# Tidied attention slots, held third weights in the last network, and products without use in three gaps of TensorE

## What was changed

- `keep_busy` gives TensorE five fp32 products of 128x512 without use behind the aggregation of the second network and five behind its dense layers, and one in each of the first four slots of the attention; they go to a bank of PSUM that nothing reads at that time.
- In `l1_first`, the groups normalised on ScalarE are 0 to 10, 12 and 14 in place of 0 to 10.
- In the attention, the subtraction of the maximum moves from GpSimd to VectorE; the Exp function is called once in slot 1; the low half of q is made ahead of the statistics' aggregation.
- The last network: the first group's first aggregation, with its halves, moves to the slot before. The last dense product has the split third weights (`w3`, made once in the attention) as stationary operand, and the split activation `h2` as moving one, in three fp32r passes of 512 columns; its output is copied to `t3` and transposed back as a sixth step. The split of `h2` adds a subtraction for each of its four parts. LAST stands later in the slot.
- The last group's layer norm takes its root on ScalarE and a reciprocal on VectorE instead of a power on GpSimd.

```diff
@@ -741,6 +741,7 @@
                     l1.tensor(pe, k)
+                keep_busy(nc, m, 7, 5)
             @block.scalar
@@ -841,6 +842,12 @@
     last.then_inc(counted, 1)
+
+
+def keep_busy(nc, m, bank, n):
+
+    for _ in range(n):
+        nc.tensor.matmul(m.ps[:, bank, :], m.ident[:, :], whole(m, "L3W3", 0, 512), start=True, stop=True)
 def late(m, name, k, a=0, b=None):
@@ -911,7 +918,7 @@
     r.AHEAD, r.SLOTS = 4, NG + 2
-    ON_ACT = 11
+    ON_ACT = tuple(range(11)) + (12, 14)
     TURN_BANK = (5, 0, 0) + (1, 7) * 6 + (1,)
@@ -929,10 +936,11 @@
         if k < NG:
-            if k < ON_ACT:
-                pe.wait_ge(normed_a, k + 1)
+            on_act = len([g for g in ON_ACT if g <= k])
+            if k in ON_ACT:
+                pe.wait_ge(normed_a, on_act)
             else:
-                pe.wait_ge(normed_v, k + 1 - ON_ACT)
+                pe.wait_ge(normed_v, k + 1 - on_act)
             pe.wait_ge(gate_act, gates_all if k else gates_all - 4)
@@ -955,7 +963,7 @@
     def norm_a(act, g):
-        act.wait_ge(shifted, g + 1)
+        act.wait_ge(shifted, len([n for n in ON_ACT if n <= g]))
         for b, x in enumerate(group4(X[:, g, :])):
@@ -964,7 +972,7 @@
             copy(act, k)
-        if r.AHEAD <= k + 3 and k + 2 < ON_ACT:
+        if r.AHEAD <= k + 3 and k + 2 in ON_ACT:
             norm_a(act, k + 2)
@@ -1003,8 +1011,8 @@
             add(v, g)
-        if ON_ACT <= k + 2 < NG:
-            n = k + 2
+        n = k + 2
+        if ON_ACT[-2] - 1 <= n < NG and n not in ON_ACT:
             v.wait_ge(ready, n + 1)
@@ -1012,7 +1020,7 @@
             count(v, g)
-        if r.AHEAD <= g - 1 < ON_ACT:
+        if r.AHEAD <= g - 1 and g - 1 in ON_ACT:
             shift(v, g - 1)
@@ -1138,6 +1148,7 @@
         guard = sb("d_guard", [128, 1])
+        early = sb("d_early", [128, 1])
         X = m.X[:, :, :].rearrange("p (g b) d -> p g (b d)", b=GB)
@@ -1146,7 +1157,7 @@
         SUM_BANK, OUT_BANK = 6, 5
-        rooted0, inverse0, normed_v = [sem(f"d_{n}") for n in ("rooted0", "inverse0", "normed_v")]
+        rooted0, inverse0, normed_v, early_exp = [sem(f"d_{n}") for n in ("rooted0", "inverse0", "normed_v", "early_exp")]
         made, scaled, back, added, counted, gathered, guarded, ready, centred, normed, lowered_a, normed_a = [
@@ -1160,8 +1171,10 @@
         SOFT = (NG // 2 + 6, NG + 6)
-        l3_tensor, l3_scalar, l3_vector, l3_gpsimd, l3_sync, L3_DEPTH = l3(nc, m, ctx, out, added2)
+        w3, l3_first, l3_tensor, l3_scalar, l3_vector, l3_gpsimd, l3_sync, L3_DEPTH = l3(nc, m, ctx, over_V, out, added2)
         L3 = FIRST + NG + 2
+        SPLIT = FIRST + NG // 2 + 6
+        split = sem("f_split")
         SLOTS = L3 + NG + L3_DEPTH
@@ -1199,10 +1212,6 @@
                     for k in range(2):
-                        if i == SOFT[k] + 1:
-
-                            pool.wait_ge(soft, 5 * k + 3)
-                            nc.gpsimd.tensor_tensor(se[:, k, :], se[:, k, :], top[:, :], ALU.subtract).then_inc(lowered, 1)
                         if i == SOFT[k] + 3:
@@ -1253,6 +1262,8 @@
                         last.then_inc(back, 1)
+                        if i < 4:
+                            keep_busy(nc, m, 7, 1)
                     if live(j, 0):
@@ -1275,6 +1286,9 @@
                         last.then_inc(scored, 1)
+                    if i == L3 - 1:
+                        pe.wait_ge(attended, 2)
+                        l3_first[0](pe)
                     if live(j, 2):
@@ -1320,6 +1334,8 @@
                         nc.scalar.activation(mv[:, 0:GB, 1], mv[:, 0:GB, 1], ACT.Sqrt, bias=guard[:, 0:1]).then_inc(rooted0, 1)
+
+                        nc.scalar.activation(early[:, :], guard[:, :], ACT.Exp).then_inc(early_exp, 1)
                     if live(i, 6):
@@ -1349,6 +1365,8 @@
                         nc.scalar.activation(y[:, :], ps[:, SUM_BANK, :], ACT.Copy).then_inc(copied, 1)
+                    if i == L3 - 1:
+                        l3_first[1](act)
                     if i >= L3:
@@ -1376,6 +1394,8 @@
                                                      ALU.max).then_inc(soft, 1)
+                        v.wait_ge(soft, 5 * k + 3)
+                        nc.vector.tensor_tensor(e, e, top[:, :], ALU.subtract).then_inc(lowered, 1)
                     if step == 2:
@@ -1412,6 +1432,8 @@
                     j = i - FIRST
+                    if i == L3 - 1:
+                        l3_first[2](v)
                     if i >= L3:
@@ -1438,13 +1460,18 @@
                         take_lo(nc, V[:, LO, i - 4, :, :], qvp[:, :, V_, :], V[:, HI, i - 4, :, :]).then_inc(qvlo, 1)
+                    if live(i, 4):
+                        take_lo(nc, q[:, parity, LO, :, :], qvp[:, :, Q_, :], q[:, parity, HI, :, :]).then_inc(qvlo, 1)
                     if live(i, 1):
                         gather_rows(nc, v, mv, stats, i - 1, counted, gathered)
-                    if live(i, 4):
-                        take_lo(nc, q[:, parity, LO, :, :], qvp[:, :, Q_, :], q[:, parity, HI, :, :]).then_inc(qvlo, 1)
                     for k in range(2):
                         if i == SOFT[k] + 5:
                             softmax(k, 5)
+                    if i == SPLIT:
+                        w = whole(m, "L3W3", 0, 4 * 128)
+                        nc.vector.tensor_copy(w3[:, HI, :], w).then_inc(split, 1)
+                        v.wait_ge(split, 1)
+                        nc.vector.tensor_tensor(w3[:, LO, :], w, f32(w3[:, HI, :]), ALU.subtract).then_inc(split, 1)
                     if live(j, 0):
@@ -1478,7 +1505,7 @@
     return made
-def l3(nc, m, ctx, out, out_read):
+def l3(nc, m, ctx, over_V, out, out_read):
     def sb(name, shape, dt=F32):
@@ -1487,34 +1514,44 @@
         return ctx.enter_context(nc.semaphore(name))
-    ax, h1, a1, h2, s3, res = over_pre2(nc, [
+    ax, h1, a1, t3, s3, res, w3 = over_pre2(nc, [
         ("f_ax", [128, 2, GN], F32R), ("f_h1", [128, 2, GN], F32), ("f_a1", [128, 2, 2, GN], F32R),
-        ("f_h2", [128, 4, GN], F32), ("f_s3", [128, 2, GN], F32R), ("f_res", [128, 2, GN], F32)])
+        ("f_t3", [128, GN], F32), ("f_s3", [128, 2, GN], F32R), ("f_res", [128, 2, GN], F32),
+        ("f_w3", [128, 2, 4 * 128], F32R)])
+    h2 = nc.alloc_sbuf_tensor_at("f_h2", [128, 2, 4, GN], F32R, offset=over_V)
     stats = sb("f_stats", [128, B, 6])
     mv = sb("f_mv", [128, B, 2])
     power = sb("f_power", [128, GB])
+    guard = sb("f_guard", [128, 1])
+    early = sb("f_early", [128, 1])
+    rooted, inverse, early_root = [sem(f"f_{n}") for n in ("rooted", "inverse", "early_root")]
     X = m.X[:, :, :].rearrange("p (g b) d -> p g (b d)", b=GB)
     outd = out.rearrange("(g b) n d -> n g b d", b=GB)
     ps = m.ps
     last_prod, added, counted, gathered, guarded, ready, written, made = [sem(f"f_{n}") for n in (
         "last", "added", "counted", "gathered", "guarded", "ready", "written", "made")]
-    prod, hi, lo = [[sem(f"f_{n}{s}") for s in range(5)] for n in ("prod", "hi", "lo")]
+    prod, hi, lo = [[sem(f"f_{n}{s}") for s in range(6)] for n in ("prod", "hi", "lo")]
     stored = [sem(f"f_stored{u}") for u in range(2)]
-    BEHIND = (0, 0, 0, 1, 1)
-    PARTS = (1, 2, 2, 4, 1)
-
-    RELU = (False, True, False, True, False)
-    BANK = ((0,), (1, 2), (3, 1), (4, 5, 6, 7), (5,))
-    LAST_BANK = 3
+    BEHIND = (0, 0, 0, 1, 1, 2)
+    PARTS = (1, 2, 2, 4, 1, 1)
+
+    RELU = (False, True, False, True, False, False)
+
+    WHOLE_F32 = (False, True, False, False, True, False)
+    BANK = ((0,), (1, 2), (3, 1), (4, 5, 6, 7), (5,), (3,))
+    LAST_BANK, FIRST_BANK = 3, 7
     LAST, NEXT = "last", "next"
-    ORDER = [(0, 0), (3, 0), LAST, (3, 1), (1, 0), (1, 1), (3, 2), (3, 3), (2, 0), (2, 1), NEXT, (4, 0)]
+    ORDER = [(0, 0), (3, 0), (5, 0), (3, 1), (1, 0), (1, 1), LAST, (3, 2), (3, 3), (2, 0), (2, 1), NEXT, (4, 0)]
     DEPTH = 3
-    BUF = (ax, h1, a1, h2, s3)
+    BUF = (ax, h1, a1, h2, t3, s3)
+
+    def single(s, k):
+        return BUF[s][:, k, :] if PARTS[s] > 1 else BUF[s][:, :]
     def pair(s, part):
@@ -1522,9 +1559,12 @@
         return PARTS[s] * g + k + 1
+    def bank(s, k, g):
+        return ps[:, FIRST_BANK if (s, g) == (0, 0) else BANK[s][k], :]
+
     def product(s, k, g):
-        o = ps[:, BANK[s][k], :]
+        o = bank(s, k, g)
         if s == 0:
@@ -1541,20 +1581,35 @@
                            a1[:, HI, t, :], a1[:, LO, t, :], t == 0, t == 1)
+        elif s == 4:
+            for t in range(4):
+                c = slice(t * 128, (t + 1) * 128)
+                last = mm3(nc, o, w3[:, HI, c], w3[:, LO, c], h2[:, HI, t, :], h2[:, LO, t, :], t == 0, t == 3)
         else:
-            for b, ob in enumerate(group4(o)):
-                c = slice(b * 128, (b + 1) * 128)
-                for t in range(4):
-                    last = nc.tensor.matmul(ob, h2[:, t, c], whole(m, "L3W3", t), start=t == 0, stop=t == 3)
+            for ob, x in zip(group4(o), group4(t3)):
```

(55 more changed lines are left out.)

## The computation

```python
x = ln(x + gnn_lstm(x, adj, ...))             # two graph layers, then LSTMs over windows of 1 to 4 nodes
# second: adjacency product, two dense layers, each with a batch norm
agg = einsum('nm,bmd->bnd', A_hat, x)
h = relu(batchnorm(agg @ W1.T + b1));  x = ln(x + batchnorm(h @ W2.T + b2))
# third: attention over 256 edges, 4 heads
Xq, Xv = x @ W_lin.T, x @ W_val.T
e = (leaky_relu(Xq[:, src] + Xq[:, dst]) * a).sum(-1) + log(adj[src, dst])
attn = segment_softmax(e, src);  x = ln(x + segment_sum(attn * Xv[:, dst], src) @ W_out.T)
# fourth: three layers with the weighting w = adj * adj
h = relu(w @ (x @ W1));  h = relu(w @ (h @ W2));  x = ln(x + w @ (h @ W3))
```

## Baseline

| What | Value |
|---|---|
| device time, median of 3 | 801.12 us |
| profiled execution, own time / span | 800.9 us / 799.2 us |
| busy: PE, PEld, DVE, ACT, POOL | 745.6, 635.2, 532.8, 463.2, 209.4 us |
| mean granted clock of TensorE | 0.982 |
| dense layers `l1_second` | about 379 to 410 us |
| attention alone | about 414 to 563 us |
| last network | about 563 us to the end |
| subtraction of a low half, DVE f_a L131, 128x512 | 692 ns |
| DVE busy in 600 to 700 us | 42.24 us of 100 |

### Profiler output for the unedited kernel

How to read it: one execution, slowest core, us unless ns; L and a number is a source line. 1 busy time by engine, 2 the same in 40 slices (tenths; PEclk the granted TensorE clock), 3 DMA queues, 4 the chain that set the end, 5 groups by cost and what they waited for, 6 DMA issues and landing times. The chain is left out here.

```text
span 799.2 us, 12375 instructions
## 1 busy us (share of the span) xinstructions
PE 745.6 (93%) x4589; PEld 635.2 (79%) x4589; DVE 532.8 (67%) x1384; ACT 463.2 (58%) x819; POOL 209.4 (26%) x262
## 2 busy tenths in 40 slices
PE   6999999999999999996967998999799999999995
PEld 6899978899998878653426776888799999999894
DVE  3899766767777698998576887798334443434344
ACT  1766677667766657785856776356644444344441
POOL 3344422121110052861004774133101001010101
PEclk9999999999999999999886999999999999999998
DMA  5211080000000000000000000000000000000001
GB/s 166 89 60 59 14 239 2 0 1 1 1 1 1 1 0 2 1 0 1 0 0 1 2 1 1 1 2 0 2 1 14 14 27 14 27 14 27 14 27 40
DMA packets 16779, 17.40 MB, mean 22 GB/s; under 512 B 1616, under 2 KB 11472, under 8 KB 16720
## 3 DMA queue, kind: packets, MB, share of 16 engines
q1 hardware_dynamic: 16720, 16.61, 7.0%
HBM read 12.41 MB, written 4.19 MB: 21 GB/s over the span
## 5 line engine op out<-in xcount | busy, mean ns | idle before, releaser
L758 ACT ACTIVATE gates<-ps,lbias 128x512 f32<-128x512 f32 (+1 forms) x252 | 147.7, 637 | 14.7 <-PE ps L112 11.2
L368 POOL TENSOR_TENSOR H<-hf,H 128x512 fp32r<-128x512 f32 (+1 forms) x36 | 50.1, 1393 | 177.8 <-DVE H L538 177.8
L110 PE MATMUL ps<-H,lstm 128*128 128x512 f32 (+1 forms) x252 | 94.3, 374 | 0.5 <-ACT gates L758 0.5
L1585 ACT ACTIVATE f_h<-ps 128x512 f32<-128x512 f32 x96 | 57.5, 599 | 64.0 <-PE ps L112 61.0
L112 PE MATMUL ps<-H,lstm 128*128 128x512 f32 (+1 forms) x252 | 92.7, 368 | 0.0
L111 PE MATMUL ps<-H,lstm 128*128 128x512 f32 (+1 forms) x252 | 92.6, 368 | 0.0
L749 ACT ACTIVATE tanc<-cell 128x512 f32<-128x512 f32 (+1 forms) x72 | 41.9, 582 | 67.8 <-DVE cell L601 56.7
L131 DVE TENSOR_TENSOR f_a<-ps,f_a 128x512 fp32r<-128x512 f32 x32 | 22.1, 692 | 84.1 <-ACT f_a L124 84.1
L532 DVE TENSOR_TENSOR hf<-gates,tanc 128x512 f32<-128x512 f32 (+1 forms) x72 | 47.7, 663 | 38.5 <-ACT tanc L749 28.5
L1548 PE MATMUL ps<-whole,f_h 128*128 128x128 f32 x512 | 59.9, 275 | 0.7 <-ACT f_h L1585 0.7
L1548 PEld LDWEIGHTS ps<-whole,f_h 128*128 128x128 f32 x512 | 58.5, 192 | 1.1 <-ACT f_h L1585 1.1
(11 more groups left out here) (230 smaller groups left out, 1866.2 us busy)
## 6 DMA issues: line engine op xcount, KB each, us to landing
fc<-in_xt SPq DMA_DIRECT2D x16, 256.0 KB, 2.7
out<-f_res SPq DMA_DIRECT2D x32, 128.0 KB, 1.9
lraw<-in_lstm_w SPq DMA_DIRECT2D x8, 256.0 KB, 2.9
late_raw<-in_late_w SPq DMA_DIRECT2D x8, 96.0 KB, 3.1
whole<-in_whole_w SPq DMA_DIRECT2D x1, 576.0 KB, 3.7
gnn<-in_gnn_w SPq DMA_DIRECT2D x1, 192.0 KB, 2.4
row_i<-in_src SPq DMA_DIRECT2D x1, 128.0 KB, 3.2
bg0b<-in_bg SPq DMA_DIRECT2D x1, 64.0 KB, 3.0
```

What stands on the lines that cost most here:

```text
L110: nc.tensor.matmul(out, wh, xh, start=start, stop=False)
L368: nc.gpsimd.tensor_tensor(lo_, cols(c, hf[:, c.q, 0:c.n]), f32(hi_), ALU.subtract).then_inc(H_done, 1)
L758: nc.scalar.activation(gates[:, c.q, g, 0:c.n], ps[:, 4 * c.q + g, 0:c.n], ACT.Tanh if g == 2 else ACT.Sigmoid, bias=m.lbias[:, col:col + ...
L1585: nc.scalar.activation(BUF[s][:, k, :], ps[:, BANK[s][k], :], ACT.Relu).then_inc(hi[s], 1)
```

## A guess before measuring

PE's work was taken to set the last network's pace, with waits and a low clock elsewhere. 801.1 - 6.8 - 2.5 - 2.5 - 2 - 2 + 1 = 786.3 us; forecast 786.5 us, between 780 and 793 us.

## Timing with the edit

The kernel now needs 0.77% less time.

| What | Before | After |
|---|---|---|
| median, same chip, 5 runs each | 800.92 us | 794.79 us (793.36 to 796.80) |
| ratio, 95% interval | 1 | 0.9923 (0.9904 to 0.9941) |
| profiled execution / its span | 800.9 / 799.2 us | 793.36 / 791.6 us |
| mean granted clock | 0.982 | 0.993 |
| PE, DVE, ACT busy | 745.6, 532.8, 463.2 us | 746.7, 574.8, 474.8 us |

A forecast was written before the change was run, and what follows sets the result against it.

The forecast's parts named there:

- The last network's slots: Last network: a group's dense product and transpositions cost about 3.2 us instead of 3.65 us, 15 times: -6.8 us.
- The first aggregation a slot sooner: Last attention slot: takes in the first aggregation, ending PE's 2.22 us wait for its low half; product leaves too: -2.5 us.
- The low half of q ahead of the statistics: Attention slots: making q's low half earlier takes most of PE's 0.27 us wait a slot: -2.5 us in all.
- The clock in the dense layers: Start of the dense layers, clock 0.66 on average: products without use fill the gap before, PE being the limit: -2 us.
- The start of the attention: Attention's start, clock 0.51: products without use fill the gap before, -2 us; the early Exp table gives back about 1 us.
- The early Exp: Attention's start: loading the Exp table early gives back about 1 us there.
- Other moves: none.: All moves of the change not otherwise priced: no effect on the time.
- The tail: Kernel's end: extra copy, transposition and subtraction +1.8 us, shorter product -0.9 us, root on ScalarE -0.9 us: no change.
- The way to slower that was named: Last network: VectorE's four added subtractions a group come late, PE idles 1.5 us in 16 groups: 817 us; slower 0.03.

## Looking back

### Why the kernel became faster by about half of what was predicted

The main cause of the measured gain is the last network. With its changes alone the kernel took 796.82 us against 802.03 us, ratio 0.9936 (0.9919 to 0.9952), that is 5.2 of the change's 6.1 us. TensorE is busy all the time there, and the new dense product with its transpositions takes 2.88 + 0.35 us where the old one took 3.57 us, so that a slot takes 13.51 us in place of 13.85 us. The products without use alone brought 3.4 us more (ratio 0.9959, 0.9944 to 0.9974). Those two add up to 8.6 us, so the rest of the change gave about 2.5 us back by the medians. By the stretches of the traces it is less: the last network with its entry and tail brought 5.5 us, the products without use 2.5 us, the order of q's low half 2.1 us and the softmax 0.8 us, while the early Exp and the norms moved to ScalarE cost 1.3 us each. That makes about 8.2 us, and the two profiled spans differ by 7.6 us; of the rest 0.3 us are a clock that fell ahead of the last pass in the tail, and 0.3 us in the attention's sums are not explained. The medians of the changed kernel and of the single changes come from different chips, and why they agree less well is not shown.

The forecast was 786.5 us, between 780 and 793 us, from a sum of -14.8 us. That the kernel became faster was right, and so were the parts that bring it; nearly every term was too large, and two losses were put at nothing. Between the sum and the spans' 7.6 us, 1.9 us lie in the last network, 1.4 us at the start of the attention, 1.3 us in the second network's aggregation, 1.2 us in the tail, 1.0 us at the entry of the last network and 0.6 us in the low half of q; 0.8 us in the softmax were gained without a forecast. Step by step:

- **The last network's slots, predicted 0.45 us a group, measured 0.34 us.** This step failed in size. The forecast took 12 steps of 0.23 us for the new product; it takes 2.88 us, as its first pass, behind a run of fp32 passes, takes 0.31 us up to the next. It took 3.65 us for the old product from the last group of all, and in a full slot that is 3.57 us. The transpositions were better than estimated, 0.35 in place of 0.44 us. In all the stretch lost 4.9 us, not 6.8 us.
- **The first aggregation a slot sooner, predicted -2.5 us, measured -1.5 us.** The mechanism was right, but its size was not. The forecast took most of the wait for the low half and of the product away. The product, 0.9 us, filled a wait of 0.7 us for the attention's y, and PE still waited 1.58 us for the low half in place of 2.22 us: ScalarE normalises a group of the attention from 559.83 us on and copies the high half only at 561.37 us, though the aggregation had ended at 560.20 us.
- **The low half of q ahead of the statistics, predicted -2.5 us.** Right in mechanism: with it alone the slots take 4.26 us in place of 4.52 us, and 1.9 us go between the eighth and the sixteenth, but only 0.1 us in the first eight. The nine waits of 440 to 480 us were 2.4 us in all, and the forecast took all of it and a little more. The kernel with it alone was not faster beyond noise, ratio 0.9992 (0.9979 to 1.0004).
- **The clock in the dense layers, predicted -2 us, measured -1.8 us.** Right: the clock from 380 to 384 us rose from 0.50 to 1.00.
- **The start of the attention, predicted -1 us net, measured +0.4 us.** This step failed. The products did keep the clock at full speed and brought 2.1 us up to the second normalisation on ScalarE, as forecast. But the forecast stopped there. Behind the last such product PE stood 1.54 us for the low half of q, whose chain runs over the statistics, GpSimd's root and ScalarE's normalisation, and between 434 and 440 us the clock was down (0.72, and 0.87 before). The products alone kept 0.9 us of the 2.1 us, the early Exp cost 1.3 us, and the order of q's low half next to nothing here: +0.4 us. What the slow stretch cost shows in a kernel with products in six slots, whose clock was full there: from the second normalisation to the eighth transposition of d_z it took 9.8 us in place of 11.1 us, 1.3 us less. With the order of q's low half alone, and no such products, it took the same 9.8 us at a full clock. In the execution with six slots the clock was down from 424 to 432 us instead (0.79), and it fell ahead of the first added product; up to the second normalisation it took 0.9 us more. With the two layer norms back on VectorE, and nothing changed in the attention, it was down from 420 to 424 us (0.57) as well, and up to that normalisation it took 1.1 us more. So the slow stretch that remains is not always at one place in the same code, and no run here removed it. The Trainium skill's page "TensorE: Matmul & The Clock Gate", Part 1, says that the default state is throttled and that activity releases it; by that rule, these traces agree, with 0.50 behind the waits of the kernel before and 1.00 once the gaps were filled, but for the slow stretches named above.
- **The early Exp, predicted +1 us, measured +1.3 us.** Its cost was seen, and it is the whole effect: it brings nothing in the softmax. Without it the softmax stretch was as short, 27.5 us. What shortened that stretch by 0.8 us is thus not the early table, and also not the order of q's low half (28.3 us with that alone); the subtraction on VectorE is what is left of the change there, and was not run alone. The Trainium skill's page "ScalarE: Activation LUTs", section "What ACT_TABLE_LOAD costs", gives about 1283 ns for the load and another 1380 ns of drain at each switch. The load of 1.28 us agrees; of the drain this trace shows nothing, the next instruction begins 0.02 us after the load ends, and here the measurement decides.
- **"Other moves: none."** This step failed. Two more layer norms on ScalarE in the second network's aggregation put the load of the Ln table and the copy of the aggregate behind them, PE waited 2.3 us for that copy, and the stretch became 1.3 us longer. With them back on VectorE it was 1.3 us shorter, the 51.6 us of the kernel before.
- **The tail, predicted 0, measured +1.2 us.** On its chain the extra subtraction, copy and transposition cost 0.72, 0.69 and 0.66 us, 2.1 us in place of 1.8 us, and the shorter product gave 0.8 us. The new root did not give 0.9 us: VectorE's last scaling begins 1.5 us behind the last statistics (786.70 to 788.20 us), where it had been 1.86 us (793.88 to 795.74 us), 0.4 us less. The last 0.3 us are the clock, which fell ahead of the last pass: the add behind it begins 1.32 us after the first of the three passes, where it had been 1.01 us. With the last network's changes alone the clock did not fall there, and the tail took 14.8 us in place of 15.1 us.

The way to slower that was named, VectorE late with its four further halves, did not come: PE was busy in all of the 100 us from 600 us on, with VectorE at 63.1 us. PE's largest wait for a low half in the slots from 582 to 776 us was 0.2 us.

What is open: the changed kernel's five runs spread from 793.36 to 796.80 us, with mean clocks of 0.988 to 0.994, and only the fastest has a trace. Where the others lost up to 3 us isn't shown.

### What to carry to other kernels

Take the price of an instruction from a full slot of the same stage and from the starts of its neighbours, with the dearer first pass behind another kind of pass, and not from the drained last group. Where a start-up runs through a chain of small steps on four engines, filling one engine's gaps may help only up to the next wait on the chain, so follow the chain a few slots further. Where the clock fell in one trace, look at other executions of the same instructions before an edit is credited with moving it. An engine with average time to spare can still be in the way at one moment: look where its table loads and its urgent copies stand in its order before another piece is given to it.

### What the runs showed of the hardware that was not expected

- A run of twelve fp32r passes of 512 columns behind fp32 passes takes 2.88 us: 0.31 us for the first, while inside a long run of them the step is 0.23 us.
- Four single-pass transpositions in a full slot take 0.35 us from their start to the next product's, where their row says 0.60 us with the drain.
- The granted clock fell though PE had waited only for short times: between 434 and 440 us of the changed kernel PE was busy for 4.46 of 6 us, with 1.54 us as its longest wait, and the mean clock was 0.72.
- The same instructions had their slow stretch at different places in different executions. With the attention's first slots unchanged, the clock was 1.00 from 420 to 428 us in the changed kernel, 0.57 from 420 to 424 us with two layer norms back on VectorE, and 0.88 from 424 to 428 us in the kernel with products in six slots, ahead of the first added one.
- A slow stretch costs by where it lies: 1.3 us between the second normalisation and the eighth slot of the changed kernel (11.1 us, or 9.8 us at a full clock), and nothing in the same part of the kernel before, which had it from 432 to 436 us (10.4 us with it and without).
